# Order of three kinds of work within a unit, two later stack loads, and one tile moved from the tail into the stream

### Which function is being tuned?

```python
def reference(x, q1_w, k1_w, q2_w, k2_w, v_w, o_w, lambda_param, w1, w3, w2):
    q1, k1, q2, k2, v = (heads(x @ w.T) for w in (q1_w, k1_w, q2_w, k2_w, v_w))
    attn1 = softmax(q1 @ k1.T / sqrt(32))
    attn2 = softmax(q2 @ k2.T / sqrt(32))
    out = (attn1 - lambda_param * attn2) @ v          # per head
    x = layernorm(x + merge(out) @ o_w.T)
    h1, h3 = x @ ternary(w1).T, x @ ternary(w3).T
    return layernorm(x + (silu(h1) * h3) @ ternary(w2).T)
    # ternary(w) = clip(round(w / mean|w|), -1, 1) * mean|w|
```

### Which lines change?

It reorders work in each unit, on TensorE from scores, transposes, side job to scores, side job, transposes, and on ScalarE from copy, exponential, side result to exponential, side result, copy. The stacks of heads 2 and 3 of the first step, loaded before the unit loop until now, are loaded at units 1 and 5 of SyncE's program. The first of the last four tiles gets its out-projection in slot 254 with the first layernorm by the helpers of the stream, and the tail handles the three others; the counts of its semaphores move accordingly.

```diff
 def stack_at(i, h):
+    if i == 0:
+        return (None, None, 1, 5)[h]
...
 def out_slot(t):
+    if t == NTILE:
+        return UNITS - 2
     return TILE0 - 6 if t == 0 else tile_base(t - 1) + 1
...
+    table[out_slot(NTILE)] = ("out", NTILE, None)
...
+    def l_order(ln, tt):
+        return QT - 1 + tt if ln else tt - 1
...
@@ last_flip
-        pe.wait_ge(l_normed, tt + 1)
+        if tt:
+            pe.wait_ge(l_normed, l_order(0, tt) + 1)
+        else:
+            pe.wait_ge(y_ok, NTILE + 1)
...
@@ tensor_program
             for a in range(2):
                 if u < UNITS:
                     scores(pe, u, a)
+                side_job(pe, u - 1 + a, 1 - a)
                 if 0 <= u - LAG < UNITS:
                     flip(pe, u - LAG, a)
-                side_job(pe, u - 1 + a, 1 - a)
             if u == UNITS + 2:
-                last_project(pe, 0)
-        last_project(pe, 1)
+                last_project(pe, 1)
         last_flip(pe, 0)
         last_project(pe, 2)
...
@@ normalise
-        dst = ffn.y[:, t % 2, :] if ln == 0 else ffn.fin[:]
+        dst = ffn.fin[:] if ln else tail.y[:, 0, :] if t == NTILE else ffn.y[:, t % 2, :]
...
@@ scalar_program
             for a in range(2):
-                if 0 <= u - LAG < UNITS:
-                    evacuate(act, u - LAG, a)
                 if u < UNITS:
                     exponentials(act, u, a)
                 if a == 0:
                     scalar_take(act, u - 1)
+                if 0 <= u - LAG < UNITS:
+                    evacuate(act, u - LAG, a)
...
-            for t in range(NTILE):
+            for t in range(NTILE + 1):
                 if u == out_slot(t) + 3:
                     normalise(act, t, 0)
...
@@ vector_tail
-        last_residual(dve, 1)
-        for tt in range(QT - 1):
-            last_y_lo(dve, tt)
-            last_normalise(dve, 0, tt + 1)
-            if tt + 2 < QT:
-                last_residual(dve, tt + 2)
+        last_y_lo(dve, 0)
+        for tt in range(2, QT):
+            last_residual(dve, tt)
+            last_y_lo(dve, tt - 1)
+            last_normalise(dve, 0, tt)
...
@@ vector_program
             if u == UNITS + 3:
-                last_residual(dve, 0)
+                last_residual(dve, 1)
...
             if u == UNITS + 4:
-                last_normalise(dve, 0, 0)
+                last_normalise(dve, 0, 1)
...
@@ sync_program
         load_w(sp, 5)
         load_stack(sp, 0, 1)
         store_job(sp, 6)
-        load_stack(sp, 0, 2)
-        load_stack(sp, 0, 3)
         load_w(sp, 6)
         for u in range(END):
...
-            for i in range(1, NSTEP):
+            for i in range(NSTEP):
                 for h in range(G):
                     if u == stack_at(i, h):
                         load_stack(sp, i, h)
...
-            for t in range(NTILE):
+            for t in range(NTILE + 1):
                 if u == out_slot(t) - 3:
                     load_tile(sp, t)
```

More of the change, by code:

```diff
@@ L612, in last_hidden @@
             else:
-                pe.wait_ge(l_step, 3 if f == 1 else 2 * QT - 1)
+                pe.wait_ge(l_step, 2 * l_order(0, 1 if f == 1 else QT - 1) + 1)
         else:
@@ L759, in normalise @@
     def normalise(act, t, ln):
-        dst = ffn.y[:, t % 2, :] if ln == 0 else ffn.fin[:]
+        dst = ffn.fin[:] if ln else tail.y[:, 0, :] if t == NTILE else ffn.y[:, t % 2, :]
         act.wait_ge(shifted[ln], t + 1)
-        if ln == 0 and t >= 2:
+        if ln == 0 and 2 <= t < NTILE:
             act.wait_ge(step[1], 2 * (t - 2) + 1)
@@ L835, in scalar_program @@
                     split_wo_hi(act, c)
-            for t in range(NTILE):
+            for t in range(NTILE + 1):
                 if u == out_slot(t) + 3:
                     normalise(act, t, 0)
-                if u == tile_base(t) + PERIOD + 4:
+                if t < NTILE and u == tile_base(t) + PERIOD + 4:
                     normalise(act, t, 1)
@@ L1011, in last_moments @@
     def last_moments(dve, ln, tt):
-        done = 2 * (QT * ln + tt)
+        done = 2 * l_order(ln, tt)
         dve.wait_ge(l_step, done + 1)
@@ L1020, in last_residual @@
         dve.wait_ge(l_res_in[tt // 2], 16)
-        dve.wait_ge(l_projected, tt + 1)
+        dve.wait_ge(l_projected, tt)
         nc.vector.tensor_tensor(tail.z[:, tt, :], psum[:, tt, :], tail.res[:, tt, :], ALU.add).then_inc(l_step, 1)
@@ L1026, in last_normalise @@
         dst = tail.z if ln else tail.y
-        dve.wait_ge(l_powed, QT * ln + tt + 1)
+        dve.wait_ge(l_powed, l_order(ln, tt) + 1)
         nc.vector.tensor_scalar(dst[:, tt, :], tail.z[:, tt, :], l_mv[:, ln, tt, 0:1], l_rstd[:, ln, tt:tt + 1], ALU.subtract,
@@ L1143, in last_power @@
     def last_power(pool, ln, tt):
-        pool.wait_ge(l_stat, QT * ln + tt + 1)
+        pool.wait_ge(l_stat, l_order(ln, tt) + 1)
         nc.gpsimd.tensor_tensor(l_mv[:, ln, tt, 1:2], l_mv[:, ln, tt, 1:2], eps[:], ALU.add).then_inc(eps_added[ln], 1)
@@ L1181, in gpsimd_program @@
                 split_w_lo(pool, w)
-        for tt in range(QT):
+        for tt in range(1, QT):
             last_power(pool, 0, tt)
@@ L1335, in store_last_tile @@
     def store_last_tile(sp, tt):
-        sp.wait_ge(l_normed, QT + tt + 1)
+        sp.wait_ge(l_normed, l_order(1, tt) + 1)
         sp.dma_start(out[T - QB + tt * P:T - QB + (tt + 1) * P, :], tail.z[:, tt, :]).then_inc(l_stored, 16)
@@ L1383, in sync_program @@
                     load_ffn_weights(sp, k)
-            for t in range(NTILE):
+            for t in range(NTILE + 1):
                 if u == out_slot(t) - 3:
                     load_tile(sp, t)
-                if u == tile_base(t) + PERIOD + 6:
+                if t < NTILE and u == tile_base(t) + PERIOD + 6:
                     store_tile(sp, t)
```

### Where does the old version spend its time?

The page is one execution under the profiler, slowest core; times in us unless marked ns, Lnnn a source line. Parts: engine busy times, 40 slices in busy tenths (PEclk is TensorE's granted clock), DMA queues, the critical chain, the costliest instruction groups (busy, mean ns, idle before and its releaser), DMA issues.

```text
span 1242.4 us, 30626 instructions
## 1 busy us (share of the span) xinstructions
PE 1181.4 (95%) x11482; PEld 945.5 (76%) x11482; DVE 1002.4 (81%) x1857; ACT 1024.3 (82%) x2009; POOL 975.0 (78%) x650
## 2 busy tenths in 40 slices
PE   8899999999999999979999999999999999999998
PEld 6788788788777778768778788787787787876753
DVE  3568888797999998779889889898898898988643
ACT  4588888867888788889899899899998998999530
POOL 2678878667878889888889889888898898899332
PEclk9899999999999999999999999999999999999999
DMA  7939987875698786773085353441563534320300
GB/s 233 250 131 236 282 224 263 237 195 154 206 282 260 221 244 188 218 212 91 19 200 127 92 128 96 123 120 36 141 153 87 129 101 118 95 73 11 107 1 34
DMA packets 129811, 189.98 MB, mean 153 GB/s; under 512 B 13120, under 2 KB 70720, under 8 KB 129280
## 3 DMA queue, kind: packets, MB, share of 16 engines
q1 hardware_dynamic: 129664, 188.02, 54.6%
HBM read 132.39 MB, written 54.39 MB: 150 GB/s over the span
## 4 chain that ended last, share of the span: by engine, by line
PE 51%; ACT 19%; DVE 11%; issue 10%; DMA 5%; SPq 4%; ACTq 0%; POOL 0%; POOLq 0%; DVEq 0%
PE psum L462 11%; PE psum L447 11%; ACT e L677 10%; PE psum L475 9%; PE psum L507 6%; ACT mixT L685 5%; DVE nmax L853 5%; PE psum L557 4%; PE psum L620 3%; PE psum L532 3%; DMA q_raw<-in_wff 2%; SPq L1254 2%; DVE q_tern L989 2%; PE psum L631 2%; PE psum L544 1%
## 5 line engine op out<-in xcount | busy, mean ns | idle before, releaser
L853 DVE TENSOR_REDUCE nmax<-psum 128x1 f32<-128x1024 f32 x512 | 623.8, 1219 | 134.8 <-PE psum L462 132.7
L677 ACT ACTIVATE e<-psum,nmax 128x1024 f32<-128x1024 f32 x512 | 582.9, 1139 | 95.8 <-DVE nmax L853 90.0
L1131 POOL TENSOR_TENSOR e<-e 128x1024 f32<-128x1024 f32 x254 | 603.4, 2376 | 21.2
L1128 POOL TENSOR_SCALAR e<-e,coef 128x1024 f32<-128x1024 f32 x254 | 284.4, 1120 | 160.3 <-DVE coef L864 157.0
L462 PE MATMUL psum<-k_st,q_st 96*128 96x512 f32 x1024 | 362.3, 435 | 31.6 <-ACT e L677 28.5
L685 ACT ACTIVATE mixT<-psum 128x512 f32<-128x512 f32 x512 | 319.3, 624 | 36.7 <-PE psum L475 33.6
L475 PEld LDWEIGHTS psum<-ident,e 128*128 128x128 f32 x2048 | 257.4, 141 | 69.7 <-issue 1.5
L475 PE MATMUL psum<-ident,e 128*128 128x128 f32 x2048 | 309.1, 273 | 0.7 <-ACT mixT L685 0.7
L462 PEld LDWEIGHTS psum<-k_st,q_st 96*128 96x128 f32 x1024 | 170.7, 192 | 77.0 <-ACT e L677 37.8
L507 PE MATMUL psum<-mixT,v_st 128*32 128x128 f32 x4096 | 138.1, 276 | 0.0
L507 PEld LDWEIGHTS psum<-mixT,v_st 128*32 128x32 f32 x4096 | 104.1, 109 | 21.6 <-issue 17.7
(11 more groups left out here) (116 smaller groups left out, 1269.9 us busy)
## 6 DMA issues: line engine op xcount, KB each, us to landing
k_st<-qk_parts SPq DMA_DIRECT2D x189, 256.0 KB, 5.1
q_st<-qk_parts SPq DMA_DIRECT2D x189, 128.0 KB, 3.0
q_raw<-in_wff SPq DMA_DIRECT2D x48, 352.0 KB, 6.0
qk_parts<-p_out_lo SPq DMA_DIRECT2D x64, 256.0 KB, 2.6
qk_parts<-p_out_hi SPq DMA_DIRECT2D x64, 256.0 KB, 3.3
p_w_raw<-in_w SPq DMA_DIRECT2D x40, 256.0 KB, 5.6
v_st<-v_rows SPq DMA_DIRECT2D x16, 512.0 KB, 5.7
w_ternary<-q_tern SPq DMA_DIRECT2D x24, 176.0 KB, 5.2
```

The costliest lines, as they stand in the source:

```text
L677: nc.scalar.activation(e[:, n % E_RING, a, :], score_bank[a].rearrange("p b k -> p (b k)"), ACT.Exp, bias=nmax[:, a, n % 2:n % 2 + 1], acc ...
L853: nc.vector.tensor_reduce(nmax[:, a, n % 2:n % 2 + 1], score_bank[a], axis=AX.XY, op=ALU.max, negate=True).then_inc(maxed[a], 1)
L1128: nc.gpsimd.tensor_scalar(e[:, n % E_RING, 1, :], e[:, n % E_RING, 1, :], coef[:, n % SUMS:n % SUMS + 1], 1.0, ALU.mult, ALU.mult).then_in ...
L1131: nc.gpsimd.tensor_tensor(e[:, n % E_RING, 0, :], e[:, n % E_RING, 0, :], e[:, n % E_RING, 1, :], ALU.add).then_inc(blended_pool, 1)
```

### What were the times without the change?

| what | value |
| --- | --- |
| time, median of 3 runs | 1246.6 us (1246.38 to 1251.06) |
| profiled execution | 1244.22 us, its span 1242.4 us |
| busy: TensorE, VectorE, ScalarE, GpSimd | 1181.4, 1002.4, 1024.3, 975.0 us |
| one transfer of a weight block, issue to landing, median | 5.6 us |
| copy of transposes, mean of 512 | 624 ns |
| maximum / exponential, mean of 512 | 1219 / 1139 ns |

### What was predicted before the run?

TensorE was taken to bound the stream of 256 units, its matmul row covering 95% of the span. Sum: 1246.6 - 9 (start) - 2.8 (tail) - 9 + 5 (steady state) = 1230.8, say 1231 us, range 1217 to 1243.

### Faster or slower?

The kernel now needs 1.1% more time.

The changed kernel takes 1262.84 us (median of 4 runs), the kernel before 1248.67 in the same comparison: ratio 1.0111, 95% interval 1.0086 to 1.0136. It is slower by 1.1%; the profiled execution's span grew from 1242.4 to 1259.2 us. Two runs of what follows, one of ten of the first experiment (1929.91 us) and one of 22 of the kernel before (1653.65 us), fell into a slower state with granted clocks of 0.557 and 0.654, and the ratios leave them out.

A forecast was written before the change was run, and what follows sets the result against it.

The forecast's parts named there:

- the steady-state term: Unit stream: scores' waits for exponentials shrink, 9 us off; side jobs' waits for o_lo and ScalarE's later o_hi, 5 on.
- the start: Before the stream: seventh weight block issued ahead of the stacks of heads 2 and 3, 9 of 11.5 us saved.
- the tail: Final chain: one out-projection of twelve matmuls moves to slot 254, whose neighbours are light, 2.8 us off.
- strongest contrary case: Stream: all 64 value slots make side jobs wait 0.6 us more for o_lo, ending at 1273 us; slower given 0.08.

The follow-up runs named there:

- the first experiment: Changed kernel with only the first half of the side job put back behind the second four transposes on TensorE: 1245.72 us, ratio 0.9973 to the kernel before.

### Why was the prediction wrong?

The forecast was 1231 us, faster; the kernel takes 1262.84 against 1248.67 us and is slower.

**The main cause: the wait for a PSUM bank lost the work that covered it.** TensorE used to make scores, then four transposes, then the first half of the side job, which waits until VectorE has read its bank empty. VectorE gives the bank free only after the first maximum of the unit and some small steps (in unit 158 of the changed kernel, a feed-forward slot, the maximum ends at 770.01, and the last read of the bank, f_g_lo, runs from 770.23 to 770.66). The transposes, 0.6 us, need nothing of that and filled the time. The change put the side job ahead of them. With that first half alone put back behind the transposes, and all else of the change kept, the kernel took 1245.72 us: 17.1 us less, of which by an estimate 2 to 3 go with a higher granted clock (at 0.990 the two took 1261.01 and 1245.73). With all of TensorE's order put back it took 1246.49, so the rest of the reordering on TensorE is without cost.

The rows show the same. The changed kernel's side jobs wait 32.0 us for o_lo and 8.8 us for f_g_lo, against 18.0 and none before; with the first half put back, 23.5 and none. In units 124 to 244, where the granted clock was 1.00 throughout, TensorE's listed waits grew by 12.1 us and the time by 10.8; with the first half put back, by 2.6 and 2.4.

The Trainium skill, page "TensorE: Matmul & The Clock Gate", section "The mechanism", says that matmuls are strictly first in, first out. By that rule ready transposes cannot pass a waiting side job, and the trace agrees: in unit 158 they start at 771.62, after the side job that had waited from the end of the scores to 770.71, though the copy that empties their bank had ended at 769.93 and the four transposes of the same blend ahead of them had begun at 769.61.

**The step that failed** is the steady-state term, "9 off and 5 on": 9 us less waiting of scores for exponentials against 5 us more waiting of side jobs for their banks. It failed in the 5.

- The 9 were right in size as waiting time. Scores wait 16.7 us for exponentials where they waited 28.5; with only the loads and the moved tile it is 24.8, so 8.1 us are the order's.
- The 5 for longer bank waits were mis-sized: they measure 14.0 more for o_lo and 8.8 for f_g_lo, 22.8 us. The forecast counted only waits already in the trace. Those for f_g_lo had been covered entirely and stood in no row; 30 of them appeared. A wait that is hidden by 0.6 us of work has no row until that work is moved.
- A shorter wait for exponentials was booked as shorter time, and that is not shown. With ScalarE's new order and TensorE's old one, scores wait 17.1 us for exponentials and side jobs 19.4 for o_lo; with both orders as before it is 24.8 and 18.2. The former kernel waits 6.5 us less in these rows and still takes 1246.49 against 1239.85 us.

Between the forecast of 1230.8 and the 1262.84 measured lie 32.0 us. By an estimate that takes waits as time, 17.8 are the bank waits, 0.9 the scores, 3.2 the start, 1.8 the tail (both below), and 2.1 the kernel before, which was slower in this comparison than the 1246.6 the sum began with. The other 6 are not placed.

**The other side had been named**: the forecast's strongest contrary case was that side jobs wait up to 0.6 us longer for o_lo, at 1273 us for all 64 value slots. The mechanism was that one, though it named only o_lo and not f_g_lo, and slower was given 8% instead of being worked out slot by slot. The timeline of unit 158 before the change shows it: the transposes begin at 761.70, and f_g_lo runs from 761.73 to 762.15, under them.

**The start was right in mechanism and too large.** The forecast had 9 us for loading the stacks of heads 2 and 3 later, so that the seventh weight block, on which ScalarE stood waiting, comes sooner. Units 0 to 8 became 5.8 us shorter. The block held ScalarE until 54.89; now ScalarE splits this block and the one before it in a row from 50.53, some 4 us sooner. The forecast had taken most of the 11.5 us of late issue and slow landing to be critical. (The row at 36.81, which it read as a load, is a store of v_rows; the sum does not change by it.) The block is now issued at 38.39 instead of 43.09, and no weight load of that stretch took more than 6.8 us, so by an estimate it was there by 46.5 instead of 54.87. ScalarE comes to the split straight from a copy, without a wait, and the chain up to there is TensorE's scores, projections and transposes from 32.89 to 49.95: what is left of the gain seems hidden behind them, which is read from the chain and was not tried. The granted clock of the first 75 us also rose, from 0.93 to 0.98; its part in the 5.8 us was not separated.

**The tail gave 1.0 us, not 2.8.** One out-projection of 2.79 us left it, but its residual and moments went between the last two blends on VectorE. The timeline of VectorE in the changed kernel, at units 255 and 256:

```profile
1176.94 1.27 DVE L888 SCALAR_TENSOR_TENSOR e<-e,coef 128x1024 f32<-128x1024 f32 x1
1178.13 0.68 DVE L939 TENSOR_TENSOR f_z<-psum,t_res 128x512 f32<-128x512 f32 x1
1178.85 0.69 DVE L931 BATCH_NORM_STATS2 stats<-f_z 128x6 f32<-128x512 f32 x1
...
1179.68 0.14 DVE L872 RECIPROCAL factors<-sums 128x1 f32<-128x1 f32 x1
...
1180.15 1.28 DVE L888 SCALAR_TENSOR_TENSOR e<-e,coef 128x1024 f32<-128x1024 f32 x1
```

The last blend, which the last transposes and so the tail wait for, starts 3.2 us after the one before it; before the change it was 1.9 us (1158.64 to 1160.55). From the first maximum of unit 255 to VectorE's last instruction the changed kernel is 1.0 us shorter, and so is the kernel that keeps only loads and tile. The loads and the tile were the good part of the change: with only these two the kernel took 1239.85 us against 1247.88, and about half of that gain remains at equal granted clock.

### What carries over to other kernels?

Before a job with a wait is moved ahead of independent work on an in-order engine, compare in the timeline when what it waits for lands with when the job would now start; the list of waits shows only those that nothing covered. A shorter wait in the list is not yet shorter time: ScalarE's new order alone took 6.5 us off the waits of scores and side jobs here, and the kernel was slower by 4 to 7 us. Where two in-order engines feed each other, look at both before one is reordered: TensorE's new order with ScalarE's old one took 1287.21 us, since copies then stood waiting for transposes (170.0 us against 33.6). Time each part of a bundled change by itself: here the loads and the tile gained, and the order hid it. And compare runs at the same granted clock before a few microseconds are put down to a change.

### What was not expected of the hardware?

The granted clock of TensorE fell to its lower level, 1.2 of 2.4 GHz, for short spells in the stretch of light slots where the feed-forward slots begin. The windows from 500 to 600 us (busy time of each engine, then the granted clock), of the changed kernel:

```profile
500.00:600.00 100.00, 89.99 (x910) 67.22 (x909) 75.68 (x148) 85.46 (x170) 82.27 (x52) 0.95 0.58 158
```

and of the one with the first half put back:

```profile
500.00:600.00 100.00, 91.28 (x971) 69.55 (x961) 81.93 (x163) 88.17 (x179) 87.61 (x60) 1.00 0.55 149
```

The spells at half rate show in single rows: 32 value matmuls took 1.94 us at 532.80 and 1.08 us at 536.06. The two profiles with the whole new TensorE order show 0.95 here, the four others 1.00. The engine had stood idle 0.39, 1.11 and 0.38 us before the last three scores ahead of the first spell, but the kernel before had much the same gaps there at full clock, so the rows don't say what tipped it. Units 96 to 124 lost 6.9 us in the changed kernel and 0.1 with the first half put back. Most of it is the clock: over these units TensorE was busy 109.8 us at a granted clock of 0.96, against 104.7 before and 105.1 with the first half put back, both at 1.00. So 5.1 of the 6.9 us are longer busy time and 1.8 are waits. That the order brings the spells about is likely, since both profiles with it have them and the four others don't, but is not shown.

Executions of one and the same kernel also differ in their mean granted clock, and the time follows it. With the first half put back, the kernel took 1239.03 us in a run at 0.997 and 1249.53 at 0.988; the changed kernel took 1258.44 at 0.992 and 1264.78 and 1264.66 at 0.987. Straight lines through the 55 runs of the six kernels (without the two named under the result), with one slope for all, give an estimate of 9.8 us for 0.01 of clock and, read at 0.992:

| kernel | us at a granted clock of 0.992 |
| --- | --- |
| before | 1247.7 |
| the change | 1259.3 |
| first half behind transposes | 1244.7 |
| TensorE's order as before | 1248.0 |
| ScalarE's order as before | 1286.2 |
| both orders as before | 1243.8 |

Each is uncertain by about 0.5 us. So read, the change costs 11.6 us, putting the first half back alone takes off 14.6, and loads and tile gain 3.9 instead of 8.0. Whether these parts themselves move the mean clock is not shown: the runs of each kernel spread over 0.005 to 0.009.
